# The first build of a gated delta-rule layer gets an order of its own

### What does this kernel compute?

```python
qkv = silu(causal_conv4(x @ qkv_w.T, conv_w))        # 16 q, 4 k, 4 v heads of 128
q = l2norm(q) / sqrt(128); k = l2norm(k)
alpha = exp(log_sigmoid(x @ gk_w.T) / 16); beta = sigmoid(x @ b_w.T)
for t in range(512):                                   # for each sequence and head
    S = S * alpha[t]
    S = S + outer(k[t], (v[t] - k[t] @ S) * beta[t])
    o[t] = q[t] @ S
o = o * rsqrt(mean(o * o) + eps) * out_norm_w * silu(x @ g_w.T)
x = layernorm(x + o @ o_w.T)
x = layernorm(x + (silu(x @ w_gate.T) * (x @ w_up.T)) @ w_down.T)
```

### What was edited?

Transfers: the first chunk of x and the k and v columns of w come first and have signals of their own, the rest follows; the identity matrices of W come by a transfer from the constants and no longer by a copy on GpSimd. TensorE: the logits of chunk 0, then k and v, then the other logits, then the gram product and k's turn, q0 and q1; the block coefficients' broadcast (E) goes to two idle banks ahead of q2 and q3. ScalarE has a list of its own for the first build: w_hi in two parts, the logits' exponentials ahead of q's taps, the logarithm behind the coefficients, q's tanh behind the decay tables, the decay rows' exponentials last. VectorE: the sigmoids between kk and bp, the taps of q0 and q1 behind bp, log_decays behind q3's taps, v_tok ahead of the substitution. GpSimd: w_lo in two parts, the masks of the decay rows behind HT. The builds from 1 on keep their order. The core of the diff (the helpers tap0, tanh, keep_k, keep_coef, exp_rows, mask_rows and keep_v are the former inline code, moved):

```diff
+            sp.dma_start(x_T[:, :, :, 0:XW], xT[:, :, :, 0:XW]).then_inc(su["x0"], 16)
+            sp.dma_start(w_raw[:, :, 0:2 * P], wqkvT[:, 0, :, 0:2 * P]).then_inc(su["wkv"], 16)
             sp.dma_start(w_gb[:], wgbT).then_inc(ld_gb, 16)
-            sp.dma_start(x_T[:], xT).then_inc(ld_x, 16)
-            sp.dma_start(w_raw[:], wqkvT[:, 0]).then_inc(ld_w.sem, 16)
-            sp.dma_start(w_conv[:], convw).then_inc(ld_small, 16)
+            sp.dma_start(w_conv[:], convw).then_inc(su["conv"], 16)
+            sp.dma_start(x_T[:, :, :, XW:], xT[:, :, :, XW:]).then_inc(ld_x, 16)
+            sp.dma_start(w_raw[:, :, 2 * P:], wqkvT[:, 0, :, 2 * P:]).then_inc(ld_w.sem, 16)
+            sp.dma_start(cst[:], const).then_inc(ld_cst, 16)
             sp.dma_start(w_on[:], onw).then_inc(ld_small, 16)
-            sp.dma_start(cst[:], const).then_inc(ld_cst, 16)
+            sp.dma_start(W[:].rearrange("p l b h t -> p (l b h) t"),
+                         const[:, C_ID:C_ID + P].unsqueeze(1).broadcast_to([P, 3 * B * GRP, P])).then_inc(su["w"], 16)
...
-                if tile == "k":
+                if build == 0 and tile in ("k", "v"):
+                    pe.wait_ge(xb_ready, 1)
+                    pe.wait_ge(su["whi_kv"], 1)
+                    pe.wait_ge(su["wlo_kv"], 1)
+                elif build == 0 and tile == "q0":
+                    w_hi_done.wait(pe, 0, 1)
+                    w_lo_done.wait(pe, 0, 1)
+                if tile == "k" and build:
...
+                def broadcast_rows(b, bank):
+
+                    spread_done.wait(pe, build, 2 * b + 2)
+                    mm(bank[:, 0:spread.shape[2]], lhsT=blockdiag, rhs=spread[:, b], start=True, stop=True)\
+                        .then_inc(spread_ready.sem, 1)
...
+                    if chain is None and tile == "V":
+                        taps_done.wait(pe, build, 6)
...
                 if chain is None:
                     project("k", build, chain)
                     project("v", build, chain)
-                    project("q0", build, chain)
+                    pe.wait_ge(ld_x, 16)
+                    logits(1, NC)
+                    pe.wait_ge(ld_cst, 16)
...
+                if chain is None:
+                    project("q0", build, chain)
                 if build is not None:
                     project("q1", build, chain)
+                if chain is None:
+                    pe.wait_ge(su["z"], 1)
+                    for b, bank in enumerate((bankO, bankY[0])):
+                        broadcast_rows(b, bank)
+                if build is not None:
                     project("q2", build, chain)
...
-            pe.wait_ge(ld_x, 16)
-            logits()
-            pe.wait_ge(ld_cst, 16)
+            pe.wait_ge(su["x0"], 16)
+            pe.wait_ge(ld_gb, 16)
+            logits(0, 1)
...
+            def first_build():
+
+                tap0("k", 0)
+                tap0("v", 0)
+                ld_w.wait(act, 0, 16)
+                fn(w_hi[:, :, 2 * P:], w_raw[:, :, 2 * P:], ACT.Copy).then_inc(w_hi_done.sem, 1)
+                tanh(kvT[0][:], 0, 2, 0)
+                copy_logits()
+                exp_logits()
+                keep_k(0)
+                tap0("q0", 0)
+                tap0("q1", 0)
+                keep_coef(0, 0, bankO)
+                keep_coef(0, 1, bankY[0])
+                ln_logits()
+                tap0("q2", 0)
+                tap0("q3", 0)
+                exp_decays()
+                tanh(qT[0][:, 0:2], 2, 2, 0)
+                tanh(qT[0][:, 2:4], 4, 2, 0)
+                exp_rows(0)
...
+            act.wait_ge(su["wkv"], 16)
+            fn(w_hi[:, :, 0:2 * P], w_raw[:, :, 0:2 * P], ACT.Copy).then_inc(su["whi_kv"], 1)
+            act.wait_ge(su["conv"], 16)
+            first_build()
+            act.wait_ge(ld_small, 16)
...
+                if run and build is not None:
                     taps("q0")
                 if finish and chain >= 2:
                     add_heads(chain - 2)
                 if build is not None:
                     G = fill[FILL.index("G") % 3]
+                    if chain is None:
+                        dve.wait_ge(ld_cst, 16)
                     for b in range(B):
 
                         gram_ready.wait(dve, build, 1)
                         tt(out=gram[bp_][:, b], in0=G[:, b * P:(b + 1) * P].unsqueeze(1).broadcast_to([P, 4, P]), in1=lmask,
                            op=ALU.mult).then_inc(gm_done.sem, 1)
+                    if chain is None:
+                        abs_logits()
...
-                    taps("q1")
...
                     if chain is None:
-                        log_decays()
+                        taps("q0")
+                        taps("q1")
                     taps("q2")
                     taps("q3")
+                    if chain is None:
+                        log_decays()
                     if build + 1 < NC:
...
+                        keep_v()
                     substitute(0, BLK // 2 - 2)
...
+                if chain is None:
+                    mask_rows()
...
-            w_low(0)
+            pool.wait_ge(su["whi_kv"], 1)
+            tt(out=w_lo[:, :, 0:2 * P], in0=w_raw[:, :, 0:2 * P], in1=w_hi[:, :, 0:2 * P], op=ALU.subtract).then_inc(su["wlo_kv"], 1)
+            w_hi_done.wait(pool, 0, 1)
+            tt(out=w_lo[:, :, 2 * P:], in0=w_raw[:, :, 2 * P:], in1=w_hi[:, :, 2 * P:], op=ALU.subtract).then_inc(w_lo_done.sem, 1)
             pool.wait_ge(ld_cst, 16)
-            nc.gpsimd.tensor_copy(W[:].rearrange("p l b h t -> p (l b h) t"),
-                                  ident.unsqueeze(1).broadcast_to([P, 3 * B * GRP, P])).then_inc(su["w"], 1)
```

More of the change, by code:

```diff
@@ L254, in build_program @@
         su = {n: sem("su_" + n) for n in (
-            "gb", "z", "abs", "exp", "exp1", "ln", "lg0", "lg", "beta", "crow", "crow_kept", "ncum", "cum", "tab", "w", "pw", "one")}
+            "gb", "z", "abs", "exp", "exp1", "ln", "lg0", "lg", "beta", "crow", "crow_kept", "ncum", "cum", "tab", "w", "pw", "one",
+            "x0", "wkv", "conv", "whi_kv", "wlo_kv")}
         cum_stored = sem("cum_stored")
@@ L567, in emit @@
                     turn_h(2, chain)
-                if build is not None:
+                if run and build is not None:
                     for b in range(B):
[L571 to L574, removed]
+                        broadcast_rows(b, claim(f"E{b}", chain, build))
                 if run:
@@ L652, in emit, with logits @@
                     project_out(last_step, 1)
-            def logits():
-                pe.wait_ge(ld_gb, 16)
-                for c in range(NC):
+            def logits(first, end):
+                for c in range(first, end):
                     for b in range(B):
@@ L662, in logits @@
                                       rhs=w_gb[:, k], start=k == 0, stop=k == KT - 1)
-                last.then_inc(su["gb"], 1)
+                if end == NC:
+                    last.then_inc(su["gb"], 1)
             def sum_decays():
@@ L746, in _, with tap0, tanh, keep_k @@
             fn = nc.scalar.activation
+            def tap0(tile, step):
+                m = CH.index(tile)
+                proj_ready.wait(act, step, m + 1)
+                if tile == "k":
+                    silu_done.wait(act, step - 1, 3)
+                view = fill[FILL.index(tile) % 3][:, 0:B * XW].rearrange("p (b t) -> p b t", b=B)
+                fn(conv[:, m], view[:, :, HALO:XW], ACT.Copy, scale=w_conv[:, group(step) * TILES + m, TAPS - 1:TAPS])\
+                    .then_inc(tap0_done.sem, 1)
+            def tanh(dst, m, n, step):
+                taps_done.wait(act, step, m + n)
+                fn(dst, conv[:, m:m + n], ACT.Tanh, scale=0.5).then_inc(tanh_done.sem, 1)
+            def keep_k(step):
+                k_turned.wait(act, step, 1)
+                supd_ready.wait(act, step - 2, 2)
+                fn(k_tok[step % 2][:], fill[FILL.index("K") % 3][:, 0:B * P].rearrange("p (b t) -> p b t", b=B), ACT.Copy)\
+                    .then_inc(ktok_done.sem, 1)
+            def keep_coef(step, b, bank):
+                spread_ready.wait(act, step, b + 1)
+                sub_done.wait(act, step - 1, 2 * b + 2)
+                fn(coef[:, b], bank[:, 0:coef.shape[2]], ACT.Copy).then_inc(coef_done.sem, 1)
+            def exp_rows(step):
+                for b in range(B):
+                    dmask_done.wait(act, step, b + 1)
+                    for h in range(GRP):
+                        d = DT[step % 2][:, b, h]
+                        last = fn(d, d, ACT.Exp, bias=tcol(T_NCUM, chunk(step), b, group(step), h))
+                    last.then_inc(dexp_done.sem, 1)
+            def first_build():
[18 more added lines that the diff above has]
+                exp_rows(0)
             def square_o(step, b):
@@ L778, in emit @@
                     bp_, bj, bc = build % 2, group(build), chunk(build)
[L780 to L788, removed]
                 def copy_hn(lv):
@@ L811, in square_q @@
```

(63 more changed lines are left out.)

### What does the profiler show before the change?

The page is one execution under the profiler, slowest core; times in us unless marked ns, Lnnn a source line. Parts: engine busy times, 40 slices in busy tenths (PEclk is TensorE's granted clock), DMA queues, the critical chain, the costliest instruction groups (busy, mean ns, idle before and its releaser), DMA issues.

```text
span 724.9 us, 14259 instructions
## 1 busy us (share of the span) xinstructions
PE 653.1 (90%) x4433; PEld 565.6 (78%) x4433; DVE 609.7 (84%) x2079; ACT 461.8 (64%) x1561; POOL 337.7 (47%) x357
## 2 busy tenths in 40 slices
PE   6548998989998999899989998999999998989896
PEld 6437887878877878698868786988697887788896
DVE  2768899898999898999989999999899996845553
ACT  2434677777675877767666867776767679643332
POOL 3245354444454454544544546354536455262432
PEclk9969899999999999999999999999999999999999
DMA  7130101020000020201100201010001040000000
GB/s 258 52 77 1 29 1 60 1 74 1 31 30 31 1 59 2 73 2 30 31 30 2 59 1 31 1 31 0 31 1 30 1 175 1 1 1 16 1 16 30
DMA packets 9595, 23.63 MB, mean 33 GB/s; under 512 B 1072, under 2 KB 3248, under 8 KB 9008
## 3 DMA queue, kind: packets, MB, share of 16 engines
q1 hardware_dynamic: 9520, 22.72, 10.3%
HBM read 21.60 MB, written 1.11 MB: 31 GB/s over the span
## 4 chain that ended last, share of the span: by engine, by line
PE 42%; DVE 38%; issue 11%; POOL 4%; ACT 2%; DMA 2%; DVEq 0%; POOLq 0%; SPq 0%; ACTq 0%
DVE zprod L1097 9%; PE bank L516 7%; DVE conv L1071 6%; PE bank L497 4%; DVE zsub L1101 4%; PE bank L716 4%; PE bank L579 3%; PE bank L472 3%; PE bank L504 3%; PE bank L454 2%; PE bank L573 2%; DVE R L1172 2%; PE bank L703 2%; PE bank L586 2%; POOL sub L1403 2%
## 5 line engine op out<-in xcount | busy, mean ns | idle before, releaser
L1071 DVE SCALAR_TENSOR_TENSOR conv<-bank,w_conv,conv 128x256 f32<-128x256 f32 x288 | 130.1, 480 | 5.3 <-ACT conv L787 0.6
L1097 DVE TENSOR_TENSOR zprod<-sub,zsub 128x20 f32<-128x20 f32 (+15 forms) x512 | 110.5, 256 | 5.7 <-POOL sub L1403 5.7
L1433 POOL TENSOR_TENSOR HT<-zsub,cst 128x512 f32<-128x512 f32 x32 | 38.1, 1213 | 143.4 <-DVE zsub L1101 143.4
L516 PEld LDWEIGHTS bank<-HT,W 128*128 128x128 f32 x768 | 90.3, 192 | 14.2 <-DVE W L1086 8.8
L516 PE MATMUL bank<-HT,W 128*128 128x64 f32 x768 | 93.2, 274 | 3.0 <-DVE W L1086 1.0
L1101 DVE TENSOR_REDUCE zsub<-zprod 128x4 f32<-128x20 f32 (+15 forms) x512 | 76.0, 188 | 0.0
L497 PE MATMUL bank<-cst,HT 128*128 128x128 f32 x384 | 57.2, 283 | 19.9 <-POOL HT L1433 12.5
L454 PE MATMUL bank<-xb_hi,w_hi 128*128 128x262 f32 x192 | 64.3, 335 | 2.3 <-DVE gram L1118 1.6
L497 PEld LDWEIGHTS bank<-cst,HT 128*128 128x128 f32 x384 | 42.1, 142 | 28.6 <-POOL HT L1433 17.1
L787 ACT ACTIVATE conv<-bank,w_conv 128x256 f32<-128x256 f32 x96 | 44.5, 471 | 27.2 <-PE bank L454 26.7
L1403 POOL TENSOR_TENSOR sub<-coef 128x1024 f32<-128x1024 f32 x32 | 61.8, 1930 | 0.0
(11 more groups left out here) (163 smaller groups left out, 1992.1 us busy)
## 6 DMA issues: line engine op xcount, KB each, us to landing
DT<-cum_rows SPq DMA_DIRECT2D x16, 512.0 KB, 4.9
w_raw<-wqkvT SPq DMA_DIRECT2D x4, 768.0 KB, 5.3
wg_raw<-wgT SPq DMA_DIRECT2D x4, 512.0 KB, 3.9
wo_raw<-owT SPq DMA_DIRECT2D x4, 512.0 KB, 4.6
x_T<-xT SPq DMA_DIRECT2D x1, 1030.0 KB, 5.1
x_res<-xtok SPq DMA_DIRECT2D x2, 512.0 KB, 5.9
ff_all<-wgateT SPq DMA_DIRECT2D x1, 1024.0 KB, 4.7
ff_all<-wupT SPq DMA_DIRECT2D x1, 1024.0 KB, 6.8
```

The costliest lines, as they stand in the source:

```text
L516: last = mm(bankH[b][:, h * HALF:(h + 1) * HALF], lhsT=W[:, lv, b, h], rhs=halves(HT[:, b, h:h + 1], lv, 1), start=True, stop=True)
L1071: stt(out=conv[:, m], in0=view[:, :, HALO - i:XW - i], scalar=w_conv[:, bj * TILES + m, TAPS - 1 - i:TAPS - i], in1=conv[:, m], op0=ALU.mu ...
L1097: tt(out=zprod[:, b, :, 0:t + 1], in0=sub[:, b, :, t, 0:t + 1], in1=zsub[:, b, :, 0:t + 1], op=ALU.mult).then_inc(z_prod.sem, 1)
L1433: tt(out=HT[:, b].rearrange("p h (k t) -> p h k t", t=BLK), in0=zsub[:, b, :, 1:].unsqueeze(2).broadcast_to([P, GRP, NB, BLK]), in1=blockd ...
```

### How fast was the old version?

| | |
|---|---|
| time, median of 3 runs | 722.58 us |
| the profiled execution's own time | 726.68 us |
| its span | 724.9 us |
| TensorE products, busy | 653.1 us (90%) |
| VectorE, busy | 609.7 us (84%) |
| ScalarE, busy | 461.8 us (64%) |
| GpSimd, busy | 337.7 us (47%) |
| mean granted TensorE clock | 0.977 |
| substitution of build 0 ends, HT of build 0 starts | 46.50 us |
| first product of chain 0's joins (L504) | 51.13 us |

### Did it help?

Run time stayed within half a per cent, up by 0.42%.

The changed kernel takes 727.87 us (median of 20 runs, 723.57 to 729.65) against 723.76 us (median of 20, 721.75 to 726.85) for the kernel before on the same chip: ratio 1.0042, 95% interval 1.0027 to 1.0058, about 3.0 us slower by that ratio (the medians alone differ by 4.1). On a second chip the ratio was 1.0041 (1.0026 to 1.0055). The profiled execution of the changed kernel took 727.87 us, its span 726.1 us, with a mean granted TensorE clock of 0.963.

A forecast was written before the change was run, and what follows sets the result against it. The prediction took the serial first build ahead of chain 0, where nothing overlaps, to move the end. HT 5.4 us earlier minus 3.1 us in the hand-over gave 2.3 us off 722.6: 720.3 us, range 716.8 to 723.2.

The forecast's parts named there:

- its price, 3.1 us: After the first build: masks and exponentials moved behind HT delay the next product from 4.6 to 7.7 us behind HT's start.
- Start of the build: First build until bp: earlier products and cheaper 128x128 logits on VectorE bring bp at about 19.7 us, not 28.13.
- From bp to the substitution: First build: part of the 10.4 us lead is lost to waits and VectorE work; substitution from 33.2 to 41.0 us.
- The hand-over up to the first join product: From HT to the next product: Hn's copy comes 7.3 us behind HT's start instead of 2.4; 3.1 us lost.
- The sum 5.4 - 3.1: Whole kernel: HT starts 5.4 us earlier, the hand-over gives back 3.1 us, so 2.3 us off 722.6.
- The outcome that the prediction gave for the slower side: First build and hand-over: q's tanh holds the substitution until 37 us, exposed exponentials still cost 3 us; 724.3 us.

### Why was the prediction wrong?

It forecast 720.3 us, 2.3 us faster; the kernel became 3.0 us slower. The main cause is the hand-over from the first build to chain 0: the masks and exponentials of the first decay rows were moved from under the substitution to behind HT. With the masks alone put back, the changed kernel ran at 0.9953 of the kernel before instead of 1.0042, 6.4 us less; with the masks alone moved in the kernel before, that ran at 1.0055, 4.0 us more. Without this move the change would have been a gain of about 0.5%. The prediction named this mechanism. The step that failed is its price, 3.1 us: it was counted up to the first join product only, with everything behind that taken to run as before.

Point by point (the changed kernel was traced twice; the numbers are the first trace's unless the second is named; bp is the scaled beta from which a build's block coefficients are made, Hn ScalarE's copy of the transposed HT, which the first join product reads):

- Start of the build, said to save about 8.4 us until bp (19.7 us instead of 28.13): it saved 7.5 (20.61; 20.74 in the second trace). VectorE's 2.42 us became 0.28, as said. The first products began at 5.37 and not 3.3 us: x was there at 4.35, and they also wait for the small weights of the logits, issued third. The 24 logit products behind v took 2.82 us in one trace and 5.16 in the other; the prediction had 5.3, and bp moved by only 0.13 us between the two. Another 0.45 us went where VectorE's multiplication for k and v took 1.14 us, with GpSimd's subtraction for w_lo running beside its first 0.6 us, and 0.69 in the kernel before.
- From bp to the substitution, said to take 13.5 us instead of 10.4: it took 14.4, and 13.5 in the second trace. The reason was named rightly (q's tanh behind the decay tables and a table load); the 0.9 us between the traces go with the products that broadcast the block coefficients (2.47 us against 1.54). Together with the later bp, HT started 4.0 us earlier (4.8 in the second trace) and not 5.4. With the two tanh put ahead of the tables the kernel took 0.9990 of the time before, so their place cost 3.7 us in the timed runs of that chip (the changed kernel stood at 1.0041), of which the trace shows 2.15 ahead of HT. The Trainium skill ("ScalarE: Activation LUTs", What ACT_TABLE_LOAD costs) gives about 1283 ns for one load of a table and about 1380 ns for a drain besides. The trace has 1.28 us for the load and no such drain: the load started 0.02 us behind the copy ahead of it, and the exponential 0.01 us behind the load. Whether the load costs anything depends on what waits behind it: at 30.85 VectorE stood idle behind it, at 26.58 it still had taps to work on.
- The hand-over up to the first join product, said to lose 3.1 us: that product came 7.4 us behind HT instead of 4.6, so 2.8 us, in both traces. So far the prediction was near: at the first join product the changed kernel led by 1.2 us (2.0 in the second trace), where 2.3 was forecast.
- The sum 5.4 - 3.1 stopped there, and that is where it failed. From the first join product to bp of build 1 the kernel before took 9.9 us, the changed one 12.0 in both traces: another 2.1 us lost. The join's 16 products took 3.51 us instead of 1.90, at a granted clock of 0.50 instead of 1.00. TensorE had been without a product for 2.58 us, waiting for Hn; the clock stood at 1.00 in that wait, fell at about 51 us with products running, and stayed down to 58 us. With the masks put back there was no pause, the clock was up after 50 us, and the same stretch took 9.8 us. But the pause by itself doesn't set the price. With the masks moved in the kernel before, TensorE waited the same 2.59 us; there the clock was low in the wait and rose 3.1 us behind it, and the stretch took 10.35 us. With the tanh put ahead the wait was 2.65 us and the stretch took 10.5; with 60 extra products ahead of HT's turn the wait was 2.58 and the stretch 12.7. So behind pauses of one length the stretch lost 0.4, 0.5, 2.1 and 2.7 us, and the loss went with the time for which the granted clock was down in that stretch: 3.1, 3.4, 6.8 and 8.3 us, against 2.4 us in the kernel before. The Trainium skill ("TensorE: Matmul & The Clock Gate", What's actually happening) says that "the default state is throttled, and activity releases the throttle". The traces agree in the main, 0.50 late in long idle times and 1.00 behind unbroken work, in both kernels; but in the changed kernel the granted clock rose as the products stopped and fell while they ran, so it follows the work with a delay.

The sum by the first trace is then 7.5 us gained until bp, 3.5 lost until HT, 2.8 until the join and 2.1 in it: 0.8 us behind at bp of build 1 (rounded terms), 1.2 us at the end of the span (in the second trace, 0.0 and 1.1). The timed runs say 3.0 us. The profiled execution of the kernel before took 726.68 us against a median of 723.76, so it shows that kernel from its slower side, and the pair of traces understates the difference. Which later stretch holds the rest stays open. The mean granted clock doesn't tell: the changed kernel's timed runs on the second chip had 0.963 to 0.973 and the kernel before 0.974 to 0.984, but the two traces differ as much (0.963 against 0.977), and there the whole difference stands in the first 70 us (0.73 against 0.88), part of it a stretch where the record of the kernel before shows 1.00 at the pace of the lower level. One stretch that can vary is seen: behind a wait of 1.5 us at about 70 us the clock fell in the traces of both kernels (16 products in 3.75 us) and stayed up in the traces with extra products (2.02 us).

The outcome that the prediction gave for the slower side (q's tanh holds the substitution until 37 us, and the exponentials still cost 3 us: 1.7 us slower, where its own terms make 1.4) named two of the three losses; the third, in the join and with the clock, it didn't have.

### What carries over to other kernels?

When work is put behind a step because "nobody needs it yet", look in each engine's list at what stands behind it: here nobody needed the exponentials at 45 us, but the copies that the chain waited for stood behind them. A prologue that gets shorter leaves less time in which such side work is free, so move the side work along with it. And don't end a sum at the first instruction of the next stage: behind a pause of 2.6 us in TensorE's work that stage lost another 2.1 us in one kernel here, and 0.4 in another with the same pause.

### What did the runs show of the hardware?

- TensorE's clock can fall some microseconds after the pause is over: in the changed kernel products stopped at 47.3 us and went on at 49.89, the granted clock was 1.00 from 48 to 51 us and fell to 0.50 only then, with products running back to back. The second trace has the same: 1.00 from 48 to 50, 0.50 from 52. With the masks moved in the kernel before, products stopped at 50.8 us and went on at 53.42; there the clock was 0.50 all the while and rose at about 56.5.
- In the kernel before the granted clock is recorded as 1.00 from 5 to 30 us, while the projections follow each other every 0.22 us; from 57 us on, also at 1.00, every 0.12 us. The 24 logit products of the changed kernel took 2.82 us in one trace and 5.16 in the other, both recorded at 1.00 from 10 to 12 us. So in the first stretch of a trace the pace of the products, not the recorded clock, tells the level.
- Beside a one-input copy of 128x3072 on GpSimd (2.75 us) a VectorE operation with two inputs of 128x128 took 2.42 us, and 0.28 us without it; beside the end of GpSimd's subtraction for w_lo the multiplication for k and v took 1.14 us, and 0.69 without. While GpSimd's multiplications ran, VectorE's taps, which read a PSUM bank, kept their 0.48 us. No run took one of these away alone.
- Behind the transfer that writes 24 identity matrices, the next issue on the same queue took 7.11 us (5.99 to 13.10) where issues otherwise take 0.4 to 0.7 us; that the many short pieces of that transfer cause it was not tested. Nothing waited for it here.
